# Attention a of a four-part block: its preparation, landmark, token and global steps in another order between the local units

**Trace summary.** One profiled execution on the slowest core, in us unless ns is written; L12 is line 12 of the kernel. 1 busy time (PEld: TensorE's weight loads), 2 busy tenths in 40 slices (PEclk: granted clock), 3 DMA queues, 4 the chain that ended last, 5 costly groups with the idle time before them and its releaser, 6 DMA issues.

```text
span 1242.0 us, 22551 instructions
## 1 busy us (share of the span) xinstructions
PE 1019.3 (82%) x7580; PEld 669.5 (54%) x7637; DVE 639.6 (52%) x1452; ACT 429.0 (35%) x918; POOL 356.8 (29%) x397
## 2 busy tenths in 40 slices
PE   5568877888898988776799999946758999999990
PEld 3345554555555454643466666625546656666660
DVE  4466554556455353695753333358784543333335
ACT  3434345444352431231233333322323323333330
POOL 5456443213020100127612222212120451222220
PEclk9678869679677585597899999977877999999995
DMA  6366321101000000735611121131001231121116
GB/s 226 72 190 202 114 77 39 44 22 31 6 6 22 1 1 1 243 101 182 217 49 56 56 59 60 47 115 35 17 19 58 86 102 44 60 59 55 55 42 211
DMA packets 66265, 95.67 MB, mean 77 GB/s; under 512 B 8536, under 2 KB 50648, under 8 KB 66072
## 3 DMA queue, kind: packets, MB, share of 16 engines
q1 hardware_dynamic: 44120, 62.20, 16.2%
q0 software_dynamic: 6816, 18.65, 4.2%
q10 hardware_dynamic: 15264, 13.94, 4.2%
HBM read 47.24 MB, written 36.77 MB: 68 GB/s over the span
## 4 chain that ended last, share of the span: by engine, by line
PE 28%; issue 13%; DVE 8%; POOL 4%; DMA 3%; ACT 2%; SPq 1%; DVEq 0%; POOLq 0%
PE bank L2232 24%; POOL slots_y L1757 3%; PE bank L2328 2%; DMA stage<-in_we 1%; PE bank L2289 1%; DMA gat<-slots_y 1%; DVE work L1632 1%; DVE x L2128 1%; DVE wl L2051 1%; POOL slots_x L1744 1%; PE bank L2242 1%; DVE xnb L1967 1%; POOL place_i L1751 1%; DVE wh L2045 1%; DVE st L1945 1%
## 5 line engine op out<-in xcount | busy, mean ns | idle before, releaser
L2074 DVE TENSOR_TENSOR work<-bank,work 128x512 f32<-128x512 f32 x110 | 75.8, 689 | 257.1 <-ACT work L1833 256.9
L2232 PE MATMUL bank<-wl,xh 128*128 (+1 forms) x438 | 169.5, 387 | 3.9 <-issue 1.2
L1757 POOL DMA_INDIRECT slots_y<-work,place_i x78 | 76.7, 983 | 269.9 <-ACT work L1846 265.1
L2232 PE MATMUL bank<-wh,xh 128*128 (+1 forms) x386 | 149.4, 387 | 0.1
L2232 PE MATMUL bank<-wh,xl 128*128 (+1 forms) x440 | 133.4, 385 | 0.0
L2232 PE MATMUL bank<-wh,hTh 128*128 (+1 forms) x440 | 120.9, 275 | 9.3 <-DVE hTl L2078 9.3
L2232 PE MATMUL bank<-wh,hTl 128*128 (+1 forms) x440 | 120.9, 275 | 0.0
L2232 PE MATMUL bank<-wl,hTh 128*128 (+1 forms) x440 | 120.8, 275 | 0.0
L1846 ACT ACTIVATE work<-bank 128x256 f32<-128x256 f32 x78 | 30.0, 385 | 222.5 <-PE bank L2232 211.2
L1833 ACT ACTIVATE work<-bank 128x512 f32<-128x512 f32 x110 | 65.3, 593 | 78.8 <-PE bank L2232 75.0
L1744 POOL DMA_INDIRECT slots_x<-xnb,slot_i x64 | 66.9, 1046 | 78.6 <-DVE slot_i L2038 60.4
(11 more groups left out here) (251 smaller groups left out, 2033.4 us busy)
## 6 DMA issues: line engine op xcount, KB each, us to landing
stage<-in_we SPq DMA_DIRECT2D x27, 512.0 KB, 4.9
slots_x<-arena SPq DMA_DIRECT2D x13, 771.0 KB, 5.1
xs<-slots_x ACTq DMA_DIRECT2D x78, 128.5 KB, 2.1
gat<-slots_y SPq DMA_DIRECT2D x32, 256.0 KB, 3.0
arena<-wraw SPq DMA_DIRECT2D x32, 128.0 KB, 2.1
rows_s<-xnb SPq DMA_DIRECT2D x32, 128.0 KB, 2.6
xs<-rows_s ACTq DMA_DIRECT2D x28, 128.0 KB, 2.3
qs<-arena SPq DMA_DIRECT2D x48, 64.0 KB, 2.0
```

Source lines behind the costliest of these rows:

```text
L1757: pool.indirect_dma_start(slots_y, bass.IndirectOffsetOnAxis(ap=place_i[:, j:j + 1], axis=0), ysb[:, j % 2, :], None).then_inc(y_out[j % 2 ...
L2074: dve.tensor_tensor(hh[:, par, :], bank[U[par]][:, :], sg[:, par, :], ALU.mult).then_inc(h_ready, 1)
L2232: return pe.matmul(out, lhs, rhs, start=start, stop=stop, skip_group_check=True)
```

**Timings so far.**

- time, median of 3: 1240.33 us (1237.96 to 1267.38)
- the profiled execution: 1243.78 us
- its span: 1242.0 us
- PE busy: 1019.3 us (82%)
- DVE busy: 639.6 us (52%)
- ACT busy: 429.0 us (35%)
- POOL busy: 356.8 us (29%)

**Task.**

```python
q, k, v = split(x @ w_qkv + b_qkv)          # 32 heads of 8, rope on q and k
out_local = softmax(causal(qb @ kb.T)) @ vb  # inside blocks of 64 tokens
lmf = softmax(pool_q @ kb.T) @ vb            # 4 landmarks for each of 8 blocks
la = softmax(masked(lq @ lk.T)) @ lv         # landmarks among each other
lmf = lmf + la @ w_lm_out + b_lm_out
ra = softmax((lmf @ w_l2t_q) @ kb.T) @ vb    # landmarks look at the tokens again
lmf = lmf + ra @ w_l2t_out + b_l2t_out
gk, gv = split(lmf @ w_lm_kv + b_lm_kv)
out_global = softmax(masked(q @ gk.T)) @ gv  # tokens look at earlier landmarks
out = (1 - gate) * out_local + gate * out_global
return out @ w_out + b_out
```

**Patch.** Only `plan()` changes. The steps and their instructions are the same, and so is the order inside each kind of work; other slots are given to them.

- prepare: batches 1 to 3 start in slots 1, 13 and 27 instead of 0, 12 and 24, with the 15 steps spread unevenly over 20 slots instead of one in each of 15; the pooling attend of these batches goes by its own list, in slots 7 to 13 behind that start.
- keys: three slots later, so that the stacking DMA is issued in slot 32b - 9 and not 32b - 12.
- landmarks: still from slot 41, its last steps a slot or two sooner; the two weight transfers in slots 34 and 47 instead of 39 and 52.
- tokens (attend 4 to 7): from slots 56, 70, 85 and 97 instead of 57, 71, 85 and 99, each over 10 slots instead of 11.
- global: from slots 69, 86, 107 and 126 instead of 70, 88, 106 and 125, over 18 slots instead of 17, the first eight steps in four slots. 16 steps instead of 12 of the last phase lie in slots from 136 on.
- fill: one slot later each.

```diff
--- before.py
+++ after.py
@@ -156,30 +156,29 @@
 def plan():
 
     slots = [[] for _ in range(2 * (16 * B + 4) + 24)]
-    for b in range(1, B):
-        first = 12 * (b - 1)
-        for i in range(15):
-            slots[first + i].append(("prepare", b, i))
-        for i, at in enumerate((8, 9, 11, 13, 15)):
+    for b, first in zip(range(1, B), (1, 13, 27)):
+        for i, at in enumerate((0, 1, 1, 3, 4, 5, 7, 7, 8, 9, 10, 11, 11, 12, 19)):
+            slots[first + at].append(("prepare", b, i))
+        for i, at in enumerate((7, 9, 11, 12, 13)):
             slots[first + at].append(("attend", b, i))
-        for i, at in enumerate((-16, -15, -12)):
+        for i, at in enumerate((-13, -12, -9)):
             slots[32 * b + at].append(("keys", b, i))
     first = 41
-    for i, at in enumerate((0, 3, 4, 5, 7, 9, 10, 11, 12, 13, 14, 15, 18, 30)):
+    for i, at in enumerate((0, 3, 4, 5, 7, 9, 10, 10, 11, 12, 14, 14, 16, 29)):
         slots[first + at].append(("landmarks", 0, i))
-    slots[first - 2].append(("weights", 0, 0))
-    slots[first + 11].append(("weights", 0, 1))
-    tokens = first + 16
-    for b in range(B):
-        for i, at in enumerate((0, 1, 3, 5, 7, 8, 10, 11)):
-            slots[tokens + 14 * b + at].append(("attend", B + b, i))
+    slots[first - 7].append(("weights", 0, 0))
+    slots[first + 6].append(("weights", 0, 1))
+    for b, first in enumerate((56, 70, 85, 97)):
+        for i, at in enumerate((0, 1, 3, 5, 6, 7, 9, 10)):
+            slots[first + at].append(("attend", B + b, i))
         if b < B - 1:
-            slots[max(tokens + 14 * b + 9, 32 * b + 43)].append(("back", b, 0))
-    for b, at in enumerate((70, 88, 106, 125)):
+            slots[max(first + 8, 32 * b + 43)].append(("back", b, 0))
+    for b, first in enumerate((69, 86, 107, 126)):
         for i in range(GLOBAL_STEPS):
-            slots[at + 17 * i // GLOBAL_STEPS].append(("global", b, i))
+            at = 4 * i // 8 if i < 8 else 4 + 14 * (i - 8) // 28
+            slots[first + at].append(("global", b, i))
     for i in range(FILLS):
-        slots[1 + 2 * i].append(("fill", 0, i))
+        slots[2 + 2 * i].append(("fill", 0, i))
     return slots
```

**After the run.** Faster: a run takes 3.2% less time than it did.

The changed kernel takes 1204.29 us (median of 4, 1192.21 to 1206.46) against 1242.69 us before (median of 4, 1237.96 to 1267.38): a ratio of 0.9683, 95% interval 0.9594 to 0.9772. It is faster by 3.2%, 29 us more than forecast and outside the range. The profiled execution took 1206.46 us.

The account below looks back on a forecast made before the run. The prediction took TensorE's own work at its granted clock, plus short waits, as the bound. Its terms, -5 - 8 + 3 + 3 = -7 us, took 1240.3 to 1233 us, range 1216 to 1249 us.

Parts of the forecast that it names:

- The clock: 120 us ahead of 320 us: denser middle might be granted 0.70, not 0.82; about 17 us more work, ending at 1250 us.
- The idle time filled: Preparations and shared attend and landmark slots, 60-166 and 200-440 us: a fifth of TensorE's idle time filled, -8 us.
- The weight transfer: First landmark step, slot 41: weights asked for in slot 34 instead of 39, its 5.05 us wait vanishes, -5 us.
- The keys, issued closer to their use: Keys issued one slot ahead of their expansion instead of four: 2 or 3 us given back per batch, +3 us.
- The steps behind the last local unit: Last global phase: 16 instead of 12 of 36 steps behind the last local unit, in a short-step chain, +3 us.

**Why the prediction was wrong.**

**The main cause.** The new order leaves TensorE fewer and shorter idle spells in attention a, and that pays twice. Its idle time there fell from 71.5 to 49.6 us, and because the clock falls to half behind such spells, the same matmuls took 340.1 instead of 358.2 us, at a mean granted clock of 0.81 instead of 0.75. 22 and 18 us make the 40 us by which attention a is shorter (429.7 to 389.7 us); what comes behind it took 744.3 and 747.8 us. That the half clock really was a cost of this size is shown by the old order with 94 superfluous matmuls ahead of its waits, and no step moved: 1200.4 instead of 1246.7 us. The new order with 74 of them took 1159.4 us, some 40 us less than the old order with its own, so that a gain of this size is no accident of where the half clock fell.

**The clock, the step that failed.** The prediction forecast -7 us, the sum of four terms of idle time. It said that the change could gain idle time "or a better clock", and then had no term for the clock in its sum, without a reason; here 18 us were missed. It named the clock only as a danger, in the belief that denser work draws the half clock. The trace says the opposite, and did so before the change: TensorE was busy for 0.40 of the 2 us from 318 us on, and then ran at 0.50 of its clock for 36 us (here and below, times in the trace of the kernel before if no other is named). The stretch between 320 and 440 us, which the prediction took as the pattern of what dense work does (busy for 110 of 120 us, at a clock of 0.64), was dense because each matmul took longer there. In the first part of attention a, up to unit 24, the work was packed closer and the granted clock rose from 0.82 to 0.93. The Trainium skill, page "TensorE: Matmul & The Clock Gate", section "HAM oscillation — how this bites in real kernels", has the same pattern of waits that put the array back to half rate. By that rule, the runs with the extra matmuls agree: with extra matmuls ahead of the waits the clock in attention a was 0.90 in the old order and 0.97 in the new one, instead of 0.75 and 0.81.

The other 15 us that the prediction missed in attention a are idle time: 22 us less, where its terms came to 7.

**The idle time filled, under-sized.** The prediction spread the preparations and packed the later steps closer, and gave this 8 us in all, some fifth of the idle time of two stretches. It measured 8 us in the first 16 units alone (22.6 to 14.6 us idle), and 6.7 us from unit 24 on (30.0 to 23.3 us). Two of the waits that shrank: 5.07 to 1.51 us before the rows of batch 2 are turned, 3.16 to 0.47 us before an attend is turned. With the preparations alone moved the kernel took 1235.7 us, with landmarks, tokens and global phases alone 1228.1 us, against 1246.7 us.

**The weight transfer, right.** The prediction took away a wait of 5.05 us for the landmark weights by asking for them sooner; the wait vanished. With the transfers alone moved, the four local units around it were shorter by 5.7 us. Its place in the change is firmer than that: with the preparations moved and the transfers left, the wait grew to 7.80 us, and moving both gave 1230.0 us.

**The keys, issued closer to their use, under-sized.** The prediction gave back 3 us for keys issued later, though its own 2 or 3 us for each of three batches make 6 to 9. In the changed kernel ScalarE waited 4.47 us for the stacked keys of batch 1 and 3.25 us for those of batch 2, and TensorE stood idle 2.36 and 3.64 us at those places; behind each the clock fell for some microseconds (in the changed kernel 0.57 from 122 to 126 us, 0.55 from 202 to 208 us). With the preparations, keys and first attends alone moved, ScalarE waited 4.08 us for the keys of batch 2. No run moved the keys alone, so that these spells are owed to them whole is read from the trace, not shown.

**The steps behind the last local unit, under-sized.** The prediction said +3 us for four steps of the last global phase put there. The stretch took 31.5 instead of 26.2 us, 5.3 us more, and the turned pairs of heads come some 2 us apart as it had read. The added steps brought 5.6 us of busy time, at a clock of 0.55, and no idle time (6.1 and 5.8 us). The same work was taken out of the stretch ahead, so that it is no net cost of that size.

**What stays open.** How the clock's share splits over the parts. The idle time of a part repeated within some 3 us from kernel to kernel, but the length of the half-clock stretches did not: with the weight transfers alone moved, the part from unit 24 on, untouched, took 248 instead of 255 us; with the preparations and keys alone moved, where only keys reach into that part, it took 265 us. One program, the one with the weight transfers alone moved, gave 1223 to 1253 us in four executions, at clocks of 0.856 to 0.832. In time the whole change stands clear of this (1192 to 1206 us against 1238 to 1267 us). In clock it hardly does: its executions were granted 0.855 to 0.872, those of the kernel before, timed again beside the other runs, 0.827 to 0.854. So a few of the 18 us may be scatter. What tells a half-clock stretch of 6 us from one of 36 us is not shown either; and one idle spell of 2.63 us, in the old order with the extra matmuls, had no fall behind it.

**What to carry to other kernels.**

Where TensorE bounds a stage, read the granted clock in short windows and look at what the engine did just ahead of each fall: a wait of 2 to 5 us can cost several times its length in the work behind it, and "busy" at half clock is not work that needs the time. Here a wait of 2.12 us stood ahead of 34.7 us of work at half clock, some 17 us of which the full clock would have saved (an estimate, half of the busy time). Price the removal of such a wait with its half-clock stretch, with a range that allows for scatter of 10 us and more per kernel. If the wait can't be removed, a few cheap matmuls into a free bank, put ahead of it, are worth a run; how few would do was not tried.

**What the runs showed that I had not expected.**

- Superfluous work made the kernel faster: 94 matmuls of 128x512 bf16 by 46 us (3.9%) in the old order, and 74 of them in the new one by 45 us (1204.3 to 1159.4 us).
- High busy time did not bring the full clock back soon. In the kernel before TensorE was busy for 34.71 us from 320 to 356 us and granted 0.50 throughout, whereas in the old order with extra matmuls it held 1.00 from 372 to 440 us with the same kind of work:

```profile
372.00:440.00 68.00, 62.52 (x669) 37.00 (x668) 37.80 (x122) 32.06 (x62) 7.35 (x12) 1.00 0.01 1
```
